# A state-space and binarized-FFN layer on 8 cores: weights handed over transposed, first unit in token halves, magnitudes of the second weight on VectorE

**Profile.** One profiled execution on the slowest core, in us unless ns is written; L12 is line 12 of the kernel. 1 busy time (PEld: TensorE's weight loads), 2 busy tenths in 40 slices (PEclk: granted clock), 3 DMA queues, 4 the chain that ended last, 5 costly groups with the idle time before them and its releaser, 6 DMA issues.

```text
span 2177.3 us, 30336 instructions; the slowest of 8 cores (2169.9 to 2177.3 us)
## 1 busy us (share of the span) xinstructions
PE 2089.6 (96%) x9868; PEld 978.3 (45%) x9868; DVE 1245.5 (57%) x1977; ACT 817.4 (38%) x1016; POOL 376.9 (17%) x776
## 2 busy tenths in 40 slices
PE   4679999999999999999999999999999999999997
PEld 3445544444444444444444444444444444444443
DVE  7725884664747475564748466474747556473403
ACT  6777525143342515233241514334251523324230
POOL 1110212121211212121121212121121212111100
PEclk9889999999999999999999999999999999999999
DMA  8758524333332414334341433333242433422210
GB/s 255 240 152 259 160 58 145 78 127 91 112 97 74 148 51 145 78 117 103 107 111 39 155 78 127 92 112 97 73 149 51 145 78 116 112 83 68 68 39 39
DMA packets 184283, 241.14 MB, mean 111 GB/s; under 512 B 133016, under 2 KB 133182, under 8 KB 183872
## 3 DMA queue, kind: packets, MB, share of 16 engines
q1 hardware_dynamic: 184128, 239.21, 36.8%
HBM read 169.96 MB, written 37.75 MB: 95 GB/s over the span
## 4 chain that ended last, share of the span: by engine, by line
PE 90%; DVE 4%; ACT 2%; issue 2%; DMA 1%; SPq 1%; POOL 0%; DVEq 0%; POOLq 0%; ACTq 0%
PE pb L553 40%; PE pc L571 38%; PE pc L524 5%; PE pb L506 4%; PE pt L472 2%; DVE raw L949 1%; ACT xs L701 1%; DVE raw L951 1%; DMA wst<-w 0%; SPq L244 0%; DVE xs L1051 0%; ACT gel L707 0%; PE pc L506 0%; DVE pool L1043 0%; PE pt L465 0%
## 5 line engine op out<-in xcount | busy, mean ns | idle before, releaser
L553 PE MATMUL pb<-n2fm,w1r 128*128 128x512 bf16 x4096 | 907.2, 381 | 7.6 <-ACT gel L772 6.3
L571 PE MATMUL pc<-w2r,gel 128*128 128x512 fp8e4 x4096 | 896.0, 379 | 0.0
L553 PEld LDWEIGHTS pb<-n2fm,w1r 128*128 128x128 fp8e4 x4096 | 401.5, 98 | 490.4 <-issue 18.7
L571 PEld LDWEIGHTS pc<-w2r,gel 128*128 128x128 bf16 x4096 | 400.8, 98 | 483.6 <-issue 0.6
L772 ACT ACTIVATE gel<-pb,b1col,a1col 128x512 bf16<-128x512 f32 x512 | 396.9, 776 | 472.7 <-PE pb L553 471.9
L742 ACT ACTIVATE pool<-pool,rsn 128x1024 f32<-128x1024 f32 x128 | 158.1, 1235 | 806.9 <-POOL rsn L374 806.9
L369 POOL TENSOR_SCALAR te<-mv 128x1 f32<-128x1 f32 x256 | 103.7, 405 | 1702.6 <-DVE mv L955 1665.8
L1064 DVE TENSOR_TENSOR pool<-pc,a2rep 128x1024 f32<-128x1024 f32 x64 | 78.2, 1221 | 398.5 <-PE pc L571 398.0
L372 POOL TENSOR_TENSOR rsn<-te,mhalf 128x1 f32<-128x1 f32 x256 | 167.7, 655 | 38.6 <-POOL te L369 1.2
L1043 DVE TENSOR_TENSOR pool<-pc,n1tm 128x1024 f32<-128x1024 f32 x64 | 78.4, 1224 | 141.3 <-PE pc L524 140.8
L1051 DVE TENSOR_TENSOR xs<-xs,pool 128x1024 f32<-128x1024 f32 x64 | 78.4, 1225 | 100.4 <-ACT pool L742 99.2
(11 more groups left out here) (118 smaller groups left out, 1048.5 us busy)
## 6 DMA issues: line engine op xcount, KB each, us to landing
w1r<-scr_w SPq DMA_DIRECT2D x128, 512.0 KB, 3.5
xs<-x SPq DMA_DIRECT2D x64, 512.0 KB, 7.3
out<-xs SPq DMA_DIRECT2D x64, 512.0 KB, 3.0
xl<-x SPq DMA_DIRECT2D x60, 512.0 KB, 5.2
gel<-w SPq DMA_DIRECT2D x32, 512.0 KB, 6.2
wst<-w SPq DMA_DIRECT2D x24, 512.0 KB, 6.3
scr_w<-xs SPq DMA_DIRECT2D x8, 512.0 KB, 6.5
pool<-w SPq DMA_DIRECT2D x8, 512.0 KB, 5.2
```

The lines of the kernel that those rows point to most:

```text
L553: mm = e.matmul(pb[hb % 2][:, :], w[:, k * 512 + hbq * 128:k * 512 + (hbq + 1) * 128], n2fm[:, k * T:(k + 1) * T], start=(k == 0), stop=(k ...
L571: mm = e.matmul(pcm[m % 2][:, ng * 512:(ng + 1) * 512], gel[:, hb * T + m * 128:hb * T + (m + 1) * 128], w2r[:, hb * H + ng * 512:hb * H + ...
```

**Timings so far.**

| | before |
|---|---|
| time, median of 3 runs (us) | 2223.53 |
| time, lowest and highest (us) | 2183.26 and 2465.16 |
| span of the profiled execution (us) | 2177.3 |
| spans of the 8 cores in it (us) | 2169.9 to 2177.3 |
| TensorE matmul busy | 2089.6 us, 96% |
| VectorE busy | 1245.5 us, 57% |
| ScalarE busy | 817.4 us, 38% |
| GpSimd busy | 376.9 us, 17% |
| HBM, mean over the span | 95 GB/s |

**Reference program.**

```python
def attn(x):                       # x: layernormed input; P = 256 modes, H = 1024
    Bu = einsum('blh,pht->blpt', x, B_mat)         # B_mat [256, 1024, 2]
    # per mode a 2x2 recurrence M along the 4096 positions (associative scan);
    # step, S, alpha come from steps_raw, G_raw, A_raw (sigmoid, relu, tanh)
    ys = second component of the scan of (M, F(Bu))
    Cy = einsum('blpt,hpt->blht', ys, C_mat)       # C_mat [1024, 256, 2]
    return Cy[..., 0] - Cy[..., 1] + x * D_vec

def binarize(w):                   # scale of a row times the signs
    return mean(abs(w), axis=1, keepdims=True) * sign(w)

def ffn(x):                        # w1 [4096, 1024], w2 [1024, 4096]
    h = gelu(einsum('bsd,hd->bsh', x, binarize(w1)) + b1)
    return einsum('bsh,dh->bsd', h, binarize(w2)) + b2

x = x + layernorm(attn(layernorm(x)))
x = x + layernorm(ffn(x))
```

**Patch.** The host hands over all weights with the contraction on the partitions, and D, b2 repeated over the partitions, so that nothing of them is transposed or broadcast on the chip. The sign of w1 is one operation of ScalarE per 128x1024 tile into the space of w2 in SBUF; unit 0 takes its first FFN weights from there. A column sum of the magnitudes is now over partitions: for w1 the magnitudes are made by VectorE, GpSimd or ScalarE in turn (`way`) and summed by small matmuls with a constant (`a1_sums`); for w2 VectorE alone adds all 32 tiles (`wabs`), and one pair of matmuls with a constant finishes `a2rep`. Unit 0 is scanned and sent through ffn1 in two halves of 256 tokens; its ffn2 goes over three token tiles at once behind the signs, and the fourth after `a2rep`. The ring of x tiles has 10 slots instead of 7, the staging 9 and then 5 tiles, and the last tile of the last unit is evacuated and stored in halves.

```diff
-NSLOT = 7
-NEARLY = 24
+NSLOT = 10
...
+        def way(j):
+
+            if j < 20:
+                return "GVGS"[j % 4]
+            if j < 32:
+                return "G" if j in (20, 22, 24, 26) else "V"
+            return "V"
...
+            def ffn1_half(th, hb):
+
+                if hb == 0:
+                    e.wait_ge(dve_done, V_["evac", "t3", 2 * th + 1])
+                if th == 0:
+                    e.wait_ge(act_done, A_["wsgn", hb])
...
+                t0 = th * (T // 2)
+                for k in range(8):
+                    mm = e.matmul(pb[hb % 2][:, 0:T // 2], w2r[:, hb * 1024 + k * 128:hb * 1024 + (k + 1) * 128],
+                                  n2fm[:, k * T + t0:k * T + t0 + T // 2], start=(k == 0), stop=(k == 7))
...
+            for i in range(4):
+                t1(0, i)
+            for b in range(4):
+                b_group(0, b)
+            a1_sums(*range(15))
+            c_tile(0, 0)
+            c_tile(0, 1)
+            a1_sums(15, 16, 17)
+            t3(0)
+            t3(1)
+            for hb in range(32):
+                if hb == 4:
+                    a1_sums(18, 19)
+                if hb in (9, 18, 23):
+                    a1_sums(*range(20 + 4 * (9, 18, 23).index(hb), 24 + 4 * (9, 18, 23).index(hb)))
+                ffn1_half(0, hb)
+                if hb in (10, 14):
+                    c_tile(0, 2 + (10, 14).index(hb))
+            t3(2)
+            t3(3)
+            for hb in range(32):
+                ffn1_half(1, hb)
+                if hb in (14, 16, 18, 20):
+                    b_group(1, (14, 16, 18, 20).index(hb))
+            for hb in range(32):
+                if hb % 4 == 0:
+                    e.wait_ge(act_done, A_["wsgn", 35 + hb])
+                for m in (1, 2, 0):
+                    ffn2(0, m, hb)
+                if hb in (12, 15, 18, 21):
+                    c_tile(1, (12, 15, 18, 21).index(hb))
+            e.wait_ge(dve_done, V_["mix", 1, 3])
+            e.wait_ge(dve_done, V_["wabs", 63])
             for ng in range(2):
+                mm = e.matmul(ptw[:, ng * 512:(ng + 1) * 512], avg2[:, :], a2rep[:, ng * 512:(ng + 1) * 512],
                               start=True, stop=True)
             mm.then_inc(pe_done, 1)
+            E_.did("a2rep")
             for hb in range(32):
+                ffn2(0, 3, hb)
+                if hb in (10, 14, 22, 26):
+                    b_group(2, (10, 14, 22, 26).index(hb))
...
             def wabs(*js):
 
-                for j in js:
-                    e.wait_ge(pe_done, E_["w", j, 1])
-                    e.tensor_reduce(a2acc[:, j - 32:j - 31], stage(j), mybir.AxisListType.X, A,
-                                    apply_absolute_value=True).then_inc(dve_done, 1)
+                for j in (i for j in js for i in ((j - 1, j) if j >= 35 else (j,))):
+                    e.wait_ge(*staged(j))
+                    if j < 32:
...
+                    else:
+                        if j == 36:
+                            e.wait_ge(pe_done, E_["a1", 31])
+                        after(V_.n)
+                        e.tensor_reduce(asum[:, 0:256],
+                                        stage(j).rearrange("q (k j) -> q j k", k=4), mybir.AxisListType.X, A,
+                                        apply_absolute_value=True).then_inc(dve_done, 1)
+                        after(V_.did())
+                        acc = a2rep[:, (j % 4) * 256:(j % 4 + 1) * 256]
+                        e.tensor_tensor(acc, acc, asum[:, 0:256], A).then_inc(dve_done, 1)
                     V_.did("wabs", j)
...
+            stats1(1, 2)
+            stats1(1, 3)
+            wabs(32)
+            for i in range(4):
+                dterm(1, i)
+            wabs(33)
+            umul(1, 0)
+            umul(1, 1)
+            wabs(35)
+            tail(1, 0)
+            umul(1, 2)
+            wabs(37)
+            tail(1, 1)
...
+            wabs(45)
+            mix(1, 0)
+            wabs(47)
+            mix(1, 1)
+            wabs(49)
+            x1(1, 0)
+            wabs(51)
+            x1(1, 1)
+            wabs(53)
+            mix(1, 2)
+            wabs(55)
+            mix(1, 3)
+            x1(1, 2)
+            wabs(57)
+            x1(1, 3)
+            wabs(59)
+            stats1(2, 0)
+            wabs(61)
+            stats1(2, 1)
+            wabs(63)
             e.wait_ge(pe_done, E_["a2rep"])
```

More of the change, by code:

```diff
@@ L134, in build_program @@
         gp_done = sem("gp_done")
[L135 to L138, removed]
+        d_prm = sem("d_prm")
+        d_bcol = sem("d_bcol")
+        d_BC = [sem("d_B"), sem("d_C"), sem("d_D"), sem("d_b2")]
+        d_wst = [sem(f"d_wst{r}") for r in range(9)]
+        d_w1w = [sem(f"d_w1w{r}") for r in range(8)]
         d_w1s = [sem(f"d_w1r{r}") for r in range(3)]
@@ L259, in sp_program @@
[L259 to L263, removed]
+            e.dma_start(out=pv[:, 0:6], in_=d_par).then_inc(d_prm, 16)
+            load_xs(0, 0)
+            load_xs(0, 1)
+            e.dma_start(out=xl[0][:, 0:128], in_=d_id).then_inc(d_BC[3], 16)
@@ L264, in sp_program @@
+            load_xs(0, 2)
+            load_xs(0, 3)
             for h in range(2):
                 e.dma_start(out=bcF[:, h * 2048:(h + 1) * 2048],
-                            in_=d_B[h * 128:(h + 1) * 128, :, :].rearrange("p h t -> p (h t)")).then_inc(d_BC[0], 16)
-            for j in range(8):
-                load_w(j)
-            e.dma_start(out=bcF[:, 4096:8192].rearrange("p (db qt) -> p db qt", db=8),
-                        in_=d_C.rearrange("(db p) q t -> p db (q t)", p=128)).then_inc(d_BC[1], 16)
@@ L296, in sp_program @@
[L296 to L312, removed]
+                            in_=d_B[:, h * 2048:(h + 1) * 2048]).then_inc(d_BC[0], 16)
@@ new lines, in sp_program @@
+            load_w(0)
+            load_w(1)
+            for h in range(2):
+                e.dma_start(out=bcF[:, 4096 + h * 2048:4096 + (h + 1) * 2048],
+                            in_=d_C[:, h * 2048:(h + 1) * 2048]).then_inc(d_BC[1], 16)
+            e.dma_start(out=xl[1][:, :], in_=d_D).then_inc(d_BC[2], 16)
+            e.dma_start(out=b1col[:, :], in_=d_b1).then_inc(d_bcol, 16)
+            for j in range(2, 64):
+                load_w(j)
+                if j >= 12 and j % 4 == 0 and j <= 28:
+                    keep_w1((j - 12) // 4)
+                if j == 32:
+                    keep_w1(5)
+                    keep_w1(6)
+                    load_xs(1, 0)
+                    load_xs(1, 1)
+                if j == 33:
+                    load_xs(1, 2)
+                    load_xs(1, 3)
+                if j == 36:
+                    keep_w1(7)
+                    for i in range(4):
+                        turn1(1, i)
+                if j == 44:
+                    e.wait_ge(dve_done, V_["ys", 0, 3])
+                    e.dma_start(out=b2rep[:, :], in_=d_b2).then_inc(d_BC[2], 16)
+                if j == 56:
+                    load_xl(2, 0)
+                    load_xl(2, 1)
+                if j == 58:
+                    turn3(1, 0)
+                    turn3(1, 1)
+                if j == 62:
+                    turn3(1, 2)
@@ L319, in sp_program @@
                 v, w = u + 1, u + 2
[L320 to L327, removed]
-                if v < NU:
-                    load_xs(v, 1)
-                load_w1(8 * u + 4)
-                if v < NU:
-                    load_xs(v, 2)
-                for p in range(5, 8):
-                    load_w1(8 * u + p)
+                if u == 1:
+                    load_w1(11)
+                    load_xs(2, 0)
+                    load_xs(2, 1)
+                    load_xl(3, 0)
+                    load_xl(3, 1)
+                    load_w1(12)
+                    load_xs(2, 2)
+                    load_xs(2, 3)
+                    load_w1(13)
+                    store(0, 2)
+                    store(0, 3)
+                    load_w1(14)
+                    load_w1(15)
+                else:
+                    store(u - 1, 2)
+                    if v < NU:
+                        load_xs(v, 0)
+                    store(u - 1, 3)
+                    load_w1(8 * u + 3)
+                    if w < NU:
+                        load_xl(w, 0)
+                        load_xl(w, 1)
+                    if v < NU:
+                        load_xs(v, 1)
+                    load_w1(8 * u + 4)
+                    if v < NU:
+                        load_xs(v, 2)
+                        load_xs(v, 3)
+                    for p in range(5, 8):
+                        load_w1(8 * u + p)
                 if w < NU:
@@ L356, in sp_program @@
             store(NU - 1, 2)
-            store(NU - 1, 3)
+            z = (4 * NU - 1) % NSLOT
+            for h in range(2):
+                e.wait_ge(dve_done, V_["outh", h])
+                e.dma_start(out=dram_tile(d_out, NU - 1, 3)[:, h * 512:(h + 1) * 512],
```

(241 more changed lines are left out.)

784 lines of the change are left out of this document (342 added, 442 removed).

**Predicted.** VectorE was taken to set the new pace in unit 0, TensorE to bound the kernel from ffn1 of unit 1. The sum was 2183 - 33 + 5 - 2 = 2153; the forecast was 2150 us, range 2110 to 2195.

**Outcome.** The kernel now needs 3.5% more time.

The changed kernel is slower: the ratio of its times to those of the kernel before is 1.035, with a 95% interval of 1.032 to 1.038. The lowest times were 2255.55 us after and 2178.58 us before, the spans of the profiled executions 2253.7 and 2177.3 us. The medians shown with the result, 2281.03 and 2203.4 us, contain runs in which some cores had a lower clock; the ratio leaves them out.

The account below looks back on a forecast made before the run.

Parts of the forecast that it names:

- ffn1 of unit 1: End of unit 0: with no wait between, it starts near 294 us, 33 us earlier; ScalarE sign waits may cost 5 to 14.
- the B groups of unit 1: In unit 0, after both halves of ffn1 have begun: they arrive at about 159 us.
- VectorE's last sum: Unit 0, from the B groups of unit 1: VectorE has 108 us of work, to about 266 us.
- the engine: Unit 0: VectorE sets the new pace, reducing 32 tiles of w2 instead of 16, beside 13 of w1.
- the ending: End of the kernel: the halved ending gives 2 to 3 us.
- the price of a tile: VectorE in unit 0: a w2 tile with its 256-wide add was estimated at 1.8 us, with the waits.
- The 53 us of the forecast: VectorE in unit 0, behind the B groups of unit 1: 53 us for tiles 34 to 63.
- its strongest way to the other side: Unit 0: slow GpSimd w1 sums and TensorE's low clock in ffn2 put unit 1 near 345, kernel 2200 us; no separate chance.
- the first half of ffn1: Unit 0: it can begin at about 98 us instead of 122.2, the second half at about 143.
- the point of departure: Kernel before: ffn1 of unit 1 was taken to start at 327.4 us, with TensorE bounding the kernel from there.
- what follows VectorE's last sum: End of unit 0: a2rep, the fourth ffn2 tile, four B groups and an evacuation wait take 28 us more.
- normalizations behind all gelus: Unit 1: normalizations come only after all gelus and may hold the B groups up by some 5 us.

**Why the prediction was wrong.**

The forecast was 2150 us, 1.5% less than the 2183 us of the kernel before; the kernel became 3.5% slower, with a span of 2253.7 instead of 2177.3 us. ffn1 of unit 1 was put at 294 us and started at 379.5. By the steps of the forecast, the B groups of unit 1 came 37 us late (196.3 instead of 159), from there to VectorE's last sum it took 139.7 us instead of 108, and from there to ffn1 43.6 us instead of 28.

**The main cause.** VectorE became the engine that sets most of the length of unit 0, above all through the magnitudes of w2. Before, it reduced 16 tiles in 19.5 us, in a stretch in which it had waited 51.5 us for transposes. Now each of 28 tiles takes a reduction of 1.91 us, an add of 0.43 us and 0.2 us between. With just these left out, ffn1 of unit 1 started 47.9 us earlier and the kernel took 2204.0 us of span instead of 2253.7, which is 49.7 of the 76.4 us lost. (Unsummed tiles are no finished kernel: this shows where the time went, not what can be won.) TensorE, freed of 512 transposes, waits for it: 50.9 us for signs of w2, which hang on VectorE's reductions by their staging tiles and by the normalizations in front of them.

**Right: the engine.** The forecast said that VectorE would set the pace from the B groups of unit 1 on, that nothing would be won in the 15 units behind the first, and that the ending would give 2 to 3 us. The first is borne out by the kernel without the sums. Units 2 to 15 are nearly equal (558 matmuls in 120 us at clock 1.00; 2.1 us lost over all of them), and from the last matmul to the end it is now 9.5 us instead of 12.9.

**Wrong: the price of a tile.** 1.8 us for a tile of w2 was worked out from a reduction of 1.22 us in the trace before. That one read its tile in the order of memory. The new one reads floats 1024 bytes apart and takes 1.91 us, and the tile 2.53. The 53 us of the forecast for the last 30 tiles of w2 become about 75 by these durations (an estimate from them). That is 22 of the 32 us by which the stretch up to VectorE's last sum was longer than forecast; no run splits up the other 10 us. With the reductions in the order of memory they took 1.22 us again, and ffn1 of unit 1 started 21.6 us earlier. The Trainium skill, "SBUF — State Buffer", section "Door 1: The DMA port swizzle", says that SBUF has lines of 16 bytes and that an access which goes to a new line each time pays for it; by that rule the stride costs, and the two runs agree (1.91 against 1.22 us).

**Wrong: GpSimd was left out of the sum.** The first half of ffn1 was put at 98 us and came at 111.5. GpSimd's operations of 2.0 to 2.3 us held up VectorE's small ones (2.2 instead of 0.43 us), and TensorE waited 8.5 us for GpSimd's sums. Without its wide operations the first half started at 102.6 us, the B groups of unit 1 14.8 us earlier and its ffn1 15.2 us earlier. The forecast had this only as its strongest way to the other side, with unit 1 at 345 us. The Trainium skill, same page, section "SBUF: two separate sides", describes an exclusive lock between the two engines, held for a whole instruction, that also catches VectorE operations with two inputs in SBUF when GpSimd's operation reads SBUF. The trace agrees: the blocked operations of 256 elements have two such inputs and end 0.3 us behind GpSimd's.

**Undersized: the first half of ffn1.** 45 us were allowed for it, from 98 to 143 us. It took 68.5 us, at a mean granted clock of 0.76, and still 58.0 us, at 0.81, when the sums of 28 tiles of w2, the stride, GpSimd's wide operations and the new order of unit 1 were all taken out. There the B groups of unit 1 came at 175.2 us, 16 us behind the forecast. What half-sized matmuls, the small matmuls of the sums and the low clock each cost here is open.

**Wrong: the point of departure.** The start of ffn1 of unit 1 in the kernel before was read as 327.4 us from the chain of waits. The chain only came back to TensorE there; the timeline has the start at 312.5 us. That alone made 15 us of the expected 33 us of gain.

**Wrong: what follows VectorE's last sum.** 28 us were allowed from there to ffn1 of unit 1. It took 43.6 us, from 336.0 to 379.5. The last signs came only at 335.7 us and the product that finishes `a2rep`, the scale of w2, at 342.6. VectorE waited 8.6 us for this product, and the statistics of the last two x tiles of unit 2 stood in its queue behind that wait, up to 353.7 us. ScalarE waited 18.0 us for them, and TensorE 10.2 us for the inputs of the B groups of unit 2. The granted clock was 0.85 from 336 to 380 us, where TensorE was busy 32.4 of 44 us. The wait of TensorE was there in every run on the changed kernel (10.2 to 10.6 us), also where the sums of 28 tiles were left out and VectorE stood idle 15.2 us in front of the product. So it belongs to the order of VectorE's queue and not to the amount of its work.

**Undersized: unit 1.** 5 us were allowed for normalizations behind all gelus; it was 10.7 us. The reason was wrong too: with the old order back the unit took only 2.2 us less, and the wait turned up in front, 13.2 us for a gelu behind the normalization of the last tile of unit 0. VectorE evacuates that tile 14.8 us behind the start of ffn1 of unit 1, instead of 6.0 us, because the scans of unit 2 stand in front of it and their B groups came late. With the sums of w2 also left out it was 15.1 us, and the wait 13.4 us. So it isn't the backlog of the sums that is passed on.

With the sums of the 28 tiles, the stride of the other reductions, GpSimd's wide operations and the new order of unit 1 all taken out, the kernel ran as long as the kernel before (ratio 1.001, interval 1.000 to 1.002), with ffn1 of unit 1 at 311.1 us. Together these parts are as large as the loss. The removal of the transposes doesn't show as a gain even then: TensorE waited 21.3 us for signs, 10.2 us for turned inputs and 13.4 us for a gelu. What another order of signs, C tiles and normalizations would give was not tried and is open.

**What to carry to other kernels.**

When a layout takes work off one engine, price what it asks of the others in the new access pattern: a duration from the trace holds for the stride at which it was measured. Keep in view who shares with the engine that becomes the longest queue; a helper on GpSimd made VectorE's small operations that met it five times as long. And read the start of a stage from the timeline, not from the chain, which may enter a stage in the middle.

**What was not expected of the hardware.**

- A VectorE reduction over 1024 floats costs 1.22 us in the order of memory, with 1, 128 or 256 outputs alike, and on average 1.88 to 1.93 us at strides of 128 or 256 floats.
- VectorE and GpSimd: a two-input VectorE operation of 256 floats took 2.2 us beside a GpSimd multiplication and 0.43 us without; one on 1024 floats that began inside a GpSimd multiplication took 2.78 us and ended 1.1 us behind it, and the next took 1.24 us. A TENSOR_SCALAR of 512 floats took 2.04 us beside one and 0.49 us without. Two reductions beside GpSimd operations took 1.93 and 1.96 us, hardly more than the 1.86 to 1.90 us of others of the same form.
- ffn1 in halves of 256 columns cost 296 ns a matmul on average over unit 0, with the clock at 0.57 to 0.83 from 80 to 180 us. What the halves cost by themselves was not measured.
